# Expert weights spread over the partitions by DMAs from a memory row, in place of picking matmuls on TensorE

## The chip, the cores and the metric

The kernel runs on one core of a Trainium2 chip. The metric is the device time of one execution in microseconds (us); the median of three runs of the kernel before is 1187.12 us. The profile shown is of one execution of its own, whose time stands in the table below.

## The reference, cut to what matters

`x` and `ctx` are 128 sequences of 64 tokens of 128 numbers. The first layer adds cross attention with 16 heads to `x`; the second is a mixture of 8 experts, of which each token uses 4.

```python
x = x + xattn(layernorm(x), ctx, ctx, Wq, Wk, Wv)
...
routing_weights = softmax(einsum('bsd,de->bse', x, router_w))
topk_weights, topk_indices = top_k(routing_weights, 4)
topk_weights = topk_weights / sum(topk_weights)
h = gelu(einsum('bsd,edh->bseh', x, up_w))            # 8 experts, 512 hidden
expert_outputs = einsum('bseh,ehd->bsed', h, down_w)
output = sum(topk_weights * gathered expert_outputs)
x = x + output                                        # on layernorm(x) again
```

The kernel computes all 8 experts for every token and multiplies each output by its weight, which is zero for the four experts not chosen.

## The kernel before, in words

The tokens are cut into 16 groups (`G`) of 512 tokens (`TOK`), four tiles of 128 (`PAIRS`). The program is written as steps of 32 slots (`U`), one slot for each of the 4 hidden chunks (`CH`) of the 8 experts. In each slot of a step, every engine's instruction list holds first the piece of `experts(g)`, then that of `front(g + 2)` (projections of the group after next), then that of `back(g + 1)` (attention, norm and routing of the next group). `by_group` writes this order for all engines; nothing reorders it later, and semaphores alone tie the engines together. The last two steps lack the front, and the last one the back too.

In slot s TensorE (PE) makes the up product of chunk s into `p_u` (three matmuls, hi and lo parts) and the down product of chunk s - 3 (`LAG`) into `p_y[:, e % 2]`. ScalarE (ACT) applies the gelu, twice in some slots; VectorE (DVE) and GpSimd (POOL) make the hi and lo parts. After the last chunk of expert e, DVE multiplies `p_y` by the expert's weights (`weigh`, L845), and POOL adds the product to `acc` (`add`, L503).

The weights of a group are 512 numbers for each expert, and `weigh` needs expert e's row in all 128 partitions. DVE ends the routing in slot 31 (`w_sel` to `w_split`, L819 to L833: rank, normalise, split into hi and lo), PE turns the result in slot 2 (`W_TURN`, L1081), ACT copies it to `wT` (L594). Then for each expert PE multiplies `wT` by the constant `pick` (L1050, a 128x512 matmul that puts row e into every partition), ACT copies the result from PSUM to `wb` (L583), and DVE weighs. PE's pick stands in the slots with s % 4 == 1, ACT's copy in those with s % 4 == 2, DVE's product in those with s % 4 == 3, POOL's sum in those with s % 4 == 0.

Attention uses a layout with rows placed by DMAs. SP issues 16 DMAs of 64 KB for k in slot 11 (`K_MOVE`) and 16 for q in slot 18 (`Q_OUT + 1`), after DVE's `q_hi` and `q_lo` (L703, L706) of slot 17; all of them by `spread` (L328). Behind q, SP issues the next loads of x and c and four DMAs of v (L361, L355, L409). PE's first scores (L969) stand in slot 0 and wait for all of q (`q_placed`); the scores of tiles 1 to 3 stand in slots 3, 6 and 9, and each waits for DVE's subtraction of the maximum (`probs`, L753) one slot or so earlier. `turned_out` (L718) copies the turned probabilities in slot 12.

```python
def step(g, odd, with_experts, with_back, with_front):
    for slot in range(U):
        if with_experts: experts(g, odd, slot)
        if with_front:   front(g + 2, odd, slot)
        if with_back:    back(g + 1, 1 - odd, slot, with_front)
...
for b in range(2):
    for part in range(PARTS):
        row = 2 * PARTS * DH * s + PARTS * DH * b + DH * part
        to, src = rows_of(s, b, part, slice(row, row + DH))
        eng.dma_start(f32(to), f32(src[J*DH*s:J*DH*(s+1), b, :, :])).then_inc(placed, 16)
```

Of the kernel before, what the change touches and what calls it, by code (L numbers as in the profile page):

```python
# [18 lines left out]
def build(nc, x, ctx_in, wq, wk, wv, router_w, up_w, down_w, out):  # L19
# [67 lines left out]
    with ExitStack() as stack:  # L87
# [21 lines left out]
        pick = sb("pick", [P, E, P], F32R)  # L109
# [34 lines left out]
        wT = sb("wT", [P, TOK], F32R)  # L144
# [13 lines left out]
        w_round = sb("w_round", [P, PAIRS, E], F32R)  # L158
        w_split = sb("w_split", [P, PAIRS, 2, E])
# [6 lines left out]
        wb = sb("wb", [P, TOK])  # L166
# [30 lines left out]
        pick_ready = sem("pick_ready")  # L197
# [40 lines left out]
        round_done = sem("round_done")  # L238
        compared = sem("compared")
        wT_ready = sem("wT_ready")  # L240
        wb_made = sem("wb_made")
        wb_ready = sem("wb_ready")
# [21 lines left out]
        def raw_pick():  # L264

            return h_full[:, 2:4, :].rearrange("p a m -> p (a m)")

        def raw_down():

            return ((0, 2, prod[:].rearrange("p a m -> p (a m)")), (2, 4, h_full[:, 0:2, :].rearrange("p a m -> p (a m)")),  # L270
                    (4, 6, h_full[:, 2:4, :].rearrange("p a m -> p (a m)")), (6, 7, acc[:]), (7, 8, wb[:]))
# [74 lines left out]
        def _(sp):  # L346
# [16 lines left out]
            def front(g, odd, slot):  # L363
# [34 lines left out]
                if slot == V_MOVE:  # L398
# [12 lines left out]
                    if not begun(g):  # L411
                        sp.wait_ge(pick_ready, 1)
# [23 lines left out]
        def _(pool):  # L436
            sel = raw_pick().rearrange("p (e m) -> p e m", e=E)
            nc.gpsimd.memset(ident[:], 0.0).then_inc(pool_const, 1)
            nc.gpsimd.memset(earlier[:], 1.0).then_inc(pool_const, 1)
            nc.gpsimd.memset(sel, 0.0).then_inc(pool_const, 1)  # L440
            nc.gpsimd.memset(minus_half[:], -0.5)
            nc.gpsimd.memset(e_base[:], E_BASE).then_inc(pool_const, 1)
            pool.wait_ge(pool_const, 4)
# [6 lines left out]

            nc.gpsimd.affine_select(out=sel, in_=sel, compare_op=ALU.not_equal, fill=1.0, base=0,
                                    pattern=[[-1, E], [0, P]], channel_multiplier=1).then_inc(pool_const, 1)
            pool.wait_ge(pool_const, 7)
            nc.gpsimd.affine_select(out=sel, in_=sel, compare_op=ALU.not_equal, fill=1.0, base=-E,
                                    pattern=[[-1, E], [0, P]], channel_multiplier=1).then_inc(pool_const, 1)
# [68 lines left out]
        def _(act):  # L524
# [52 lines left out]
            def spread_weight(g, e):  # L577

                act.wait_ge(wb_made, E * g + e + 1)
                if e or begun(g):  # L580

                    act.wait_ge(prod_ready, E * g + e)
                nc.scalar.copy(wb[:], p_y[:, (e + 1) % 2, :]).then_inc(wb_ready, 1)  # L583

            def experts(g, odd, slot):
                if slot % CH == 2:
                    if slot > CH:
                        spread_weight(g, slot // CH - 1)
                    elif begun(g):
                        spread_weight(g - 1, E - 1)  # L590
                if slot == W_TURN + 1:

                    act.wait_ge(wT_turned, g + 1)
                    nc.scalar.copy(wT[0:2 * E, :], p_m[0:2 * E, :]).then_inc(wT_ready, 1)  # L594
# [11 lines left out]
            def drain(g):  # L606
                spread_weight(g - 1, E - 1)
# [5 lines left out]
        def _(dve):  # L613
# [15 lines left out]
            nc.vector.memset(f32(wT[:]), 0.0).then_inc(zeroed, 1)  # L629
            dve.wait_ge(pool_const, 8)  # L630
            nc.vector.tensor_copy(pick[:].rearrange("p e m -> p (e m)"), raw_pick()).then_inc(pick_ready, 1)
# [108 lines left out]
            def back(g, odd, slot, beside):  # L740
# [25 lines left out]
                if slot == NORM2 + 2 and not begun(g):  # L766
# [3 lines left out]
                    dve.wait_ge(pick_ready, 1)  # L770
                    dve.wait_ge(zeroed, 2)
# [15 lines left out]
                if slot == ROUTE + 1:  # L787
# [7 lines left out]
                    dve.wait_ge(route_step, 6 * g + 1)  # L795
# [19 lines left out]
                if slot == ROUTE + 7:  # L815
                    dve.wait_ge(powers, PAIRS * (g + 1))
                    dve.wait_ge(route_step, 6 * g + 2)
# [4 lines left out]
                    dve.wait_ge(route_step, 6 * g + 3)  # L822
                    nc.vector.tensor_reduce(w_sum[:], w_sel[:], AX.X, ALU.add).then_inc(route_step, 1)
                    dve.wait_ge(route_step, 6 * g + 4)
                    nc.vector.reciprocal(w_inv[:], w_sum[:]).then_inc(route_step, 1)
                    dve.wait_ge(route_step, 6 * g + 5)
                    nc.vector.tensor_tensor(w_norm[:], w_sel[:], w_inv[:].unsqueeze(2).broadcast_to([P, PAIRS, E]),
                                            ALU.mult).then_inc(route_step, 1)
                    dve.wait_ge(route_step, 6 * g + 6)
                    nc.vector.tensor_copy(w_round[:], w_norm[:]).then_inc(round_done, 1)  # L830
                    dve.wait_ge(round_done, g + 1)
                    nc.vector.tensor_copy(w_split[:, :, 0, :], f32(w_round[:]))
                    nc.vector.tensor_tensor(w_split[:, :, 1, :], w_norm[:], f32(w_round[:]), ALU.subtract).then_inc(weights_ready, 1)  # L833

            def weigh(g, e):

                dve.wait_ge(down_done, U * g + CH * (e + 1))
                dve.wait_ge(wb_ready, E * g + e + 1)
# [6 lines left out]
                nc.vector.tensor_tensor(prod[:, e % 2, :], p_y[:, e % 2, :], wb[:], ALU.mult).then_inc(prod_ready, 1)  # L845
# [29 lines left out]
            def drain(g):  # L875
                weigh(g - 1, E - 1)
# [6 lines left out]
        def _(pe):  # L883
            pe.wait_ge(w_loaded, 64)
            pe.wait_ge(pool_const, 5)
# [142 lines left out]
            def down(g, unit):  # L1028
# [3 lines left out]
                if c == 0 and (e or begun(g)):  # L1032

                    pe.wait_ge(wb_ready, E * g + e)
# [7 lines left out]

            def spread_weight(g, e):

                if e == 0:
                    pe.wait_ge(wT_ready, g + 1)
                if e or begun(g):

                    pe.wait_ge(prod_ready, E * g + e)
                nc.tensor.matmul(p_y[:, (e + 1) % 2, :], pick[:, e, :], wT[:], start=True, stop=True).then_inc(wb_made, 1)  # L1050

            def experts(g, odd, slot):
# [19 lines left out]
                if c == 1:  # L1072
                    if e:
                        spread_weight(g, e - 1)
                    elif not first:
                        spread_weight(g - 1, E - 1)
                if slot == W_TURN:

                    pe.wait_ge(weights_ready, g + 1)
                    for r in range(PAIRS):  # L1080
                        mm = nc.tensor.transpose(p_m[0:2 * E, r * P:(r + 1) * P],  # L1081
                                                 w_split[:, r, :, :].rearrange("p a e -> p (a e)"), ident[:])
# [4 lines left out]
            def drain(g):  # L1087
                for unit in range(U - LAG, U):
                    down(g - 1, unit)
                    if unit == U - 2:  # L1090
                        spread_weight(g - 1, E - 1)
# [28 lines left out]
```

## Time and profile before

| | |
|---|---|
| median of three runs | 1187.12 us (1186.71 to 1187.58) |
| the profiled execution, its own time | 1186.77 us |
| its span, first to last instruction | 1185.0 us |
| PE busy | 1103.7 us (93%) |
| DVE busy | 959.6 us (81%) |
| POOL busy | 702.3 us (59%) |
| ACT busy | 688.6 us (58%) |
| mean granted TensorE clock | 0.986 of full |
| DMA moved | 55.95 MB, mean 47 GB/s |

The time of a run is 1.8 us longer than the span of its instructions. Busy time on PE counts each matmul from its start to its modelled end; since matmuls overlap, the distance from one start to the next is shorter than the length of one. The DMA share is the busy share of the core's 16 DMA engines and can pass 1.0 where packets overlap. In tables of DMAs, SPq and ACTq are the issuing queues of SP and ACT: the time there is that of issuing, not of the transfer.

### The profile page before, as it was taken

How to read it: one execution, taken by the hardware profiler on the slowest of the kernel's cores; microseconds unless marked ns; L12 is line 12 of the kernel's file. 1: busy time of each engine (PE TensorE's matmuls, PEld its weight loads, DVE VectorE, ACT ScalarE, POOL GpSimd, SP SyncE). 2: the span in 40 equal slices, each digit the busy share in tenths (PEclk: the TensorE clock that was granted, in tenths of full speed). 3: DMA queues.
4: the chain of work that ended last, by engine and by line, in shares of the span. 5: the costliest groups of instructions: out<-in, count | busy, mean ns of one | idle time of the engine just before them, and what ended most of it. 6: DMA issues, size and time to landing. Idle time of an engine off the chain costs nothing.

```text
span 1185.0 us, 18686 instructions
## 1 busy us (share of the span) xinstructions
PE 1103.7 (93%) x5987; PEld 918.4 (78%) x5987; DVE 959.6 (81%) x1937; ACT 688.6 (58%) x1110; POOL 702.3 (59%) x559
## 2 busy tenths in 40 slices
PE   3466999999999999999999999999999999999997
PEld 2365878888887878888787888878788888878875
DVE  6465898887889888888888888888888888887876
ACT  2133666565666656556665755656575665666564
POOL 4125476664747566474756557485655748566683
PEclk9977999999999999999999999999999999999999
DMA  6954362624335262433527243352724345350000
GB/s 144 120 58 41 42 57 45 49 36 48 39 53 55 46 57 32 46 40 52 53 45 62 34 42 42 51 50 45 63 36 42 41 50 49 46 45 10 1 10 9
DMA packets 132927, 55.95 MB, mean 47 GB/s; under 512 B 86240, under 2 KB 131680, under 8 KB 132832
## 3 DMA queue, kind: packets, MB, share of 16 engines
q1 hardware_dynamic: 131872, 53.70, 39.1%
q0 software_dynamic: 384, 0.53, 0.6%
q10 hardware_dynamic: 576, 0.52, 0.3%
q8 instruction: 50, 0.82, 0.3%
q14 instruction: 45, 0.37, 0.2%
HBM read 12.78 MB, written 4.19 MB: 14 GB/s over the span
## 4 chain that ended last, share of the span: by engine, by line
PE 53%; DVE 14%; SPq 12%; DMA 9%; issue 6%; POOL 3%; ACT 1%; ACTq 0%; DVEq 0%; POOLq 0%
SPq L328 12%; DMA q_rows<-q_lo 9%; PE p_m L1003 8%; PE p_u L893 6%; PE p_y L893 5%; PE p_u L895 5%; PE p_u L894 5%; PE p_y L895 5%; PE p_y L894 5%; PE p_s L969 4%; PE p_s L985 4%; DVE probs L753 2%; DVE xn L666 2%; DVE h_hi L867 2%; PE p_y L1050 1%
## 5 line engine op out<-in xcount | busy, mean ns | idle before, releaser
L513 POOL TENSOR_TENSOR h_lo<-h_full,h_hi 128x512 fp32r<-128x512 f32 x256 | 345.0, 1353 | 272.2 <-DVE h_hi L867 249.4
L599 ACT ACTIVATE h_full<-p_u 128x512 f32<-128x512 f32 x512 | 307.3, 600 | 337.6 <-PE p_u L895 328.3
L870 DVE TENSOR_TENSOR h_lo<-h_full,h_hi 128x512 fp32r<-128x512 f32 x256 | 242.7, 954 | 41.3 <-ACT h_hi L604 37.8
L893 PE MATMUL p_u<-x_hi,up_hi 128*128 128x512 f32 x512 | 217.2, 424 | 0.0
L893 PE MATMUL p_y<-h_hi,dn_hi 128*128 128x512 f32 x512 | 205.3, 401 | 2.8 <-DVE h_lo L870 1.0
L895 PE MATMUL p_u<-x_hi,up_lo 128*128 128x512 f32 x512 | 202.2, 395 | 0.0
L894 PE MATMUL p_u<-x_lo,up_hi 128*128 128x512 f32 x512 | 201.7, 394 | 0.0
L895 PE MATMUL p_y<-h_hi,dn_lo 128*128 128x512 f32 x512 | 201.7, 394 | 0.0
L894 PE MATMUL p_y<-h_lo,dn_hi 128*128 128x512 f32 x512 | 201.1, 393 | 0.0
L867 DVE CAST h_hi<-h_full 128x512 fp32r<-128x512 f32 x272 | 132.7, 492 | 22.5 <-ACT h_full L599 20.3
L604 ACT ACTIVATE h_hi<-p_u 128x512 fp32r<-128x512 f32 x240 | 143.0, 596 | 0.0
L503 POOL TENSOR_TENSOR acc<-acc,prod 128x512 f32<-128x512 f32 x96 | 136.2, 1419 | 9.3 <-DVE prod L845 9.3
L493 POOL TENSOR_TENSOR expert_p<-e_base,logits 128x8 f32<-128x8 f32 x64 | 117.7, 1856 | 35.5 <-DVE logits L796 35.5
L1003 PEld LDWEIGHTS p_m<-v_rows,probsT 128*128 128x128 f32 x1024 | 121.8, 194 | 4.0 <-issue 2.7
L893 PEld LDWEIGHTS p_y<-h_hi,dn_hi 128*128 128x128 f32 x512 | 96.0, 188 | 37.1 <-issue 15.4
L1003 PE MATMUL p_m<-v_rows,probsT 128*128 128x36 f32 x1024 | 122.1, 287 | 2.2 <-DVE att L736 2.2
L895 PEld LDWEIGHTS p_y<-h_hi,dn_lo 128*128 128x128 f32 x512 | 96.1, 188 | 23.4
L895 PEld LDWEIGHTS p_u<-x_hi,up_lo 128*128 128x128 f32 x512 | 96.4, 188 | 22.8
L894 PEld LDWEIGHTS p_y<-h_lo,dn_hi 128*128 128x128 f32 x512 | 96.2, 188 | 21.0
L893 PEld LDWEIGHTS p_u<-x_hi,up_hi 128*128 128x128 f32 x512 | 97.3, 190 | 13.8
L894 PEld LDWEIGHTS p_u<-x_lo,up_hi 128*128 128x128 f32 x512 | 97.4, 190 | 13.5
L485 POOL TENSOR_TENSOR x<-x_in,att 128x128 f32<-128x128 f32 x64 | 35.2, 550 | 114.9 <-DVE att L736 114.8
(131 smaller groups left out, 1636.7 us busy)
## 6 DMA issues: line engine op xcount, KB each, us to landing
k_rows<-k_hi SPq DMA_DIRECT2D x124, 64.0 KB
k_rows<-k_lo SPq DMA_DIRECT2D x124, 64.0 KB
q_rows<-q_hi SPq DMA_DIRECT2D x124, 64.0 KB
q_rows<-q_lo SPq DMA_DIRECT2D x124, 64.0 KB
c_in<-in_ctx_dram SPq DMA_DIRECT2D x16, 256.0 KB, 9.2
x_in<-in_x_dram SPq DMA_DIRECT2D x16, 256.0 KB, 9.2
v_rows<-v_sb SPq DMA_DIRECT2D x64, 64.0 KB, 5.6
out_dram<-c_in SPq DMA_DIRECT2D x16, 256.0 KB, 5.3
```

What stands on the lines that cost most here:

```text
L328: eng.dma_start(f32(to), f32(src[J * DH * s:J * DH * (s + 1), b, :, :])).then_inc(placed, 16)
L493: nc.gpsimd.tensor_tensor(expert_p[:, r, :], e_base[:], logits[:, r, :], ALU.pow).then_inc(powers, 1)
L503: nc.gpsimd.tensor_tensor(acc[:], acc[:] if e >= 2 else prod[:, 0, :], prod[:, e % 2, :], ALU.add).then_inc(acc_ready, 1)
L513: nc.gpsimd.tensor_tensor(h_lo[:, slot % NH, :], h_full[:, slot % NH, :], f32(h_hi[:, slot % NH, :]), ALU.subtract).then_inc(h_lo_pool, 1)
L599: nc.scalar.activation(h_full[:, slot % NH, :], p_u[:, slot % 2, :], ACT.Gelu_apprx_tanh).then_inc(h_full_ready, 1)
L604: nc.scalar.activation(h_hi[:, slot % NH, :], p_u[:, slot % 2, :], ACT.Gelu_apprx_tanh).then_inc(h_hi_act, 1)
L867: nc.vector.tensor_copy(h_hi[:, slot % NH, :], h_full[:, slot % NH, :]).then_inc(h_hi_dve, 1)
L870: nc.vector.tensor_tensor(h_lo[:, slot % NH, :], h_full[:, slot % NH, :], f32(h_hi[:, slot % NH, :]), ALU.subtract).then_inc(h_lo_dve, 1)
L893: nc.tensor.matmul(out, lhs_hi, rhs_hi, start=start, stop=False)
L894: nc.tensor.matmul(out, lhs_hi, rhs_lo, start=False, stop=False)
L895: return nc.tensor.matmul(out, lhs_lo, rhs_hi, start=False, stop=stop)
L1003: mm = nc.tensor.matmul(p_m[:, t * w:(t + 1) * w], probsT[:, r % 2, t, :], vr[:, :, :, t], start=True, stop=True)
```

## The change

`wT` becomes 8 rows of full precision. ACT copies it in slot 3 as before; SP then, in slot 4, stores it to `w_dram` in device memory, waits for the store, and issues broadcast DMAs of the rows of experts 0 and 1 into `wb[:, 0]` and `wb[:, 1]`. The rows of experts 2 to 7 are issued by ACT in slots 11, 15, 19, 23, 27 and 31, each once the buffer has been read. Each of these DMAs writes 128 x 512 numbers, 256 KB. The picks, the copies to `wb`, the hi/lo split of the weights (three DVE operations) and the building of `pick` (on POOL and DVE, at the start) are gone. DVE's products move: experts 0 to 5 from slots 7, 11, 15, 19, 23, 27 to slots 9, 12, 17, 21, 25, 29, expert 6 from slot 31 to slot 1, expert 7 from slot 3 to slot 5. POOL's sums move by two slots too. PE's down product of expert e now waits for the product of e - 2.

```diff
-        wT = sb("wT", [P, TOK], F32R)
+        wT = sb("wT", [E, TOK])
+        w_dram = nc.dram_tensor("w_dram", [2, E, TOK], F32).ap()
-        wb = sb("wb", [P, TOK])
+        wb = sb("wb", [P, 2, TOK])
...
+            def spread_weight(g, odd, e):          # SP
+                if begun(g):
+                    sp.wait_ge(prod_ready, E * g + e - 1)
+                sp.dma_start(wb[:, e % 2, :], w_dram[odd, e:e + 1, :].broadcast_to([P, TOK])).then_inc(wb_loaded[e % 2], 16)
             def experts(g, odd, slot):
+                if slot == W_TURN + 2:
+                    sp.wait_ge(wT_ready, g + 1)
+                    sp.dma_start(w_dram[odd], wT[:]).then_inc(w_stored, 16)
+                    sp.wait_ge(w_stored, 16 * (g + 1))
+                    spread_weight(g, odd, 0)
+                    spread_weight(g, odd, 1)
...
-            sel = raw_pick().rearrange("p (e m) -> p e m", e=E)
-            nc.gpsimd.memset(sel, 0.0).then_inc(pool_const, 1)
-            nc.gpsimd.affine_select(out=sel, ...)
-            nc.gpsimd.affine_select(out=sel, ...)
...
-                if slot in (0, CH) and begun(g):       # POOL
+                if slot in (2, CH + 2) and begun(g):
                     add(g - 1, E - 2 + slot // CH)
-                if slot % CH == 0 and slot // CH >= 3:
+                if slot % CH == 2 and slot // CH >= 3:
                     add(g, slot // CH - 2)
...
-                nc.scalar.copy(wb[:], p_y[:, (e + 1) % 2, :]).then_inc(wb_ready, 1)
+            def spread_weight(g, odd, e):          # ACT
+                act.wait_ge(prod_ready, E * g + e - 1)
+                act.dma_start(wb[:, e % 2, :], w_dram[odd, e:e + 1, :].broadcast_to([P, TOK])).then_inc(wb_loaded[e % 2], 16)
             def experts(g, odd, slot):
-                if slot % CH == 2:
-                    if slot > CH:
-                        spread_weight(g, slot // CH - 1)
-                    elif begun(g):
-                        spread_weight(g - 1, E - 1)
+                if slot % CH == 3 and slot // CH >= 2:
+                    spread_weight(g, odd, slot // CH)
...
-                if slot % CH == 3:                      # DVE
-                    if slot > CH:
-                        weigh(g, slot // CH - 1)
-                    elif not first:
-                        weigh(g - 1, E - 1)
+                if slot == EXP:
+                    weigh(g, 1)
+                elif slot % CH == 1 and slot != EXP + 1:
+                    if slot > 2 * CH:
+                        weigh(g, slot // CH - 2)
+                    elif not first:
+                        weigh(g - 1, E - 2 + slot // CH)
...
-                if c == 0 and (e or begun(g)):          # PE
-                    pe.wait_ge(wb_ready, E * g + e)
+                if c == 0 and (e >= 2 or begun(g)):
+                    pe.wait_ge(prod_ready, E * g + e - 1)
...
-                nc.tensor.matmul(p_y[:, (e + 1) % 2, :], pick[:, e, :], wT[:], start=True, stop=True).then_inc(wb_made, 1)
```

On DVE, around the border of two steps of the middle (group 6's routing ends with `w_sel` to `w_split`; `row_max` and `probs` are those of tile 0, `prod` is `weigh`). Before:

```order
L845 TENSOR_TENSOR prod<-p_y,wb 128x512
L867 CAST h_hi<-h_full 128x512
L870 TENSOR_TENSOR h_lo<-h_full,h_hi 128x512
L819 SCALAR_TENSOR_TENSOR w_sel<-rank,expert_p 128x32
L823 TENSOR_REDUCE w_sum<-w_sel 128x4
L825 RECIPROCAL w_inv<-w_sum 128x4
L827 TENSOR_TENSOR w_norm<-w_sel,w_inv 128x32
L830 CAST w_round<-w_norm 128x32
L832 COPY w_split<-w_round 128x4x8
L833 TENSOR_TENSOR w_split<-w_norm,w_round 128x4x8
L749 TENSOR_REDUCE row_max<-p_s 128x16
L867 CAST h_hi<-h_full 128x512
```

and now:

```order
L853 CAST h_hi<-h_full 128x512
L856 TENSOR_TENSOR h_lo<-h_full,h_hi 128x512
L808 SCALAR_TENSOR_TENSOR w_sel<-rank,expert_p 128x32
L812 TENSOR_REDUCE w_sum<-w_sel 128x4
L814 RECIPROCAL w_inv<-w_sum 128x4
L816 TENSOR_TENSOR w_norm<-w_sel,w_inv 128x32
L740 TENSOR_REDUCE row_max<-p_s 128x16
L829 TENSOR_TENSOR prod<-p_y,wb 128x512
L853 CAST h_hi<-h_full 128x512
L744 TENSOR_TENSOR probs<-p_s,row_max 128x1024
```

The product of expert 6 has moved from ahead of `w_sel` to between `row_max` and `probs`, and the three operations behind `w_norm` are gone.

On ACT, from the copy of `x_hi` in slot 22 to slot 31, the same step. Now:

```order
L572 CAST x_hi<-p_t 128x512
L577 DMA wb<-w_dram 128x512
L592 ACTIVATE h_full<-p_u 128x512 x2
L597 ACTIVATE h_hi<-p_u 128x512
L592 ACTIVATE h_full<-p_u 128x512 x2
L597 ACTIVATE h_hi<-p_u 128x512
L577 DMA wb<-w_dram 128x512
L592 ACTIVATE h_full<-p_u 128x512 x2
L597 ACTIVATE h_hi<-p_u 128x512
L592 ACTIVATE h_full<-p_u 128x512 x2
L597 ACTIVATE h_hi<-p_u 128x512
L577 DMA wb<-w_dram 128x512
```

Where each of these DMAs stands there was, one slot earlier, a copy `wb<-p_y` (L583).

## Rows read from the trace of the kernel before

**Rows 1.** The page: chain that ended last, shares of the span.

```profile
PE 53%; DVE 14%; SPq 12%; DMA 9%; issue 6%; POOL 3%; ACT 1%; ACTq 0%; DVEq 0%; POOLq 0%
SPq L328 12%; DMA q_rows<-q_lo 9%; PE p_m L1003 8%; PE p_u L893 6%; PE p_y L893 5%; PE p_u L895 5%; PE p_u L894 5%; PE p_y L895 5%; PE p_y L894 5%; PE p_s L969 4%; PE p_s L985 4%; DVE probs L753 2%; DVE xn L666 2%; DVE h_hi L867 2%; PE p_y L1050 1%
```

**Rows 2.** Stretches: one step (us, busy us by engine, PEclk, DMA share, GB/s).

```profile
core 0: us, PE busy (x) PEld busy (x) DVE busy (x) ACT busy (x) POOL busy (x), PEclk, DMA share, GB/s
580.70:649.40 68.70, 67.63 (x374) 56.42 (x374) 58.33 (x121) 42.59 (x70) 42.95 (x34) 1.00 0.41 46
```

**Rows 3.** PE in order of time (start, us, line, tiles), slot 21.

```profile
562.32 0.39 PE L1050 MATMUL p_y<-wT,pick 128*128 128x512 f32 x1
562.55 0.39 PE L893 MATMUL p_u<-x_hi,up_hi 128*128 128x512 f32 x1
```

**Rows 4.** PE in order of time: first scores of two steps.

```profile
580.77 1.08 PE L969 MATMUL p_s<-k_rows,q_rows 128*128 128x128 f32 x8 [0.22 <-DMA q_rows<-q_lo]
649.58 1.08 PE L969 MATMUL p_s<-k_rows,q_rows 128*128 128x128 f32 x8 [0.42 <-DMA q_rows<-q_lo]
```

**Rows 5.** The chain of waits (start, us, what), slots 18 to 17.

```profile
570.62 10.01 DMA q_rows<-q_lo
...
602.59 1.21 DVE probs L753
603.80 0.60 DVE prod L845
...
608.78 1.14 DVE probsT L718
609.97 1.09 PE p_s L985 x8
...
622.80 0.23 PE p_y L1050
```

**Rows 6.** SP's queue in order of time: q, v, next k.

```profile
556.80 1.30 SPq L328 DMA_DIRECT2D q_rows<-q_hi  x2
...
569.48 2.80 SPq L328 DMA_DIRECT2D q_rows<-q_lo  x2
...
575.30 3.98 SPq L409 DMA_DIRECT2D v_rows<-v_sb  x4
599.50 0.67 SPq L328 DMA_DIRECT2D k_rows<-k_hi  x1
```

**Rows 7.** Stretches: loads, k from two queues, q (columns of rows 2).

```profile
8.00:13.00 5.00, 1.65 (x5) 1.22 (x6) 3.50 (x5) 0.59 (x1) 2.07 (x10) 1.00 1.04 361
16.00:26.00 10.00, 2.74 (x7) 1.55 (x7) 5.05 (x26) 4.09 (x2) 2.05 (x2) 1.00 0.51 65
564.00:572.00 8.00, 7.96 (x40) 6.18 (x39) 5.88 (x14) 4.65 (x10) 4.65 (x3) 1.00 0.70 53
```

**Rows 8.** DVE in order of time: step border, slot 9, slot 17.

```profile
583.85 0.18 DVE L830 CAST w_round<-w_norm 128x32 fp32r<-128x32 f32 x1
...
584.26 1.22 DVE L749 TENSOR_REDUCE row_max<-p_s 128x16 f32<-128x1024 f32 x1
...
599.45 1.23 DVE L749 TENSOR_REDUCE row_max<-p_s 128x16 f32<-128x1024 f32 x1 [0.71 <-PE p_s L969]
...
623.84 0.69 DVE L703 TENSOR_SCALAR q_hi<-p_t 128x512 fp32r<-128x512 f32 x1 [0.49 <-PE p_t L895]
```

**Rows 9.** The page: DMA issues (KB each, us from issue to landing).

```profile
x_in<-in_x_dram SPq DMA_DIRECT2D x16, 256.0 KB, 9.2
out_dram<-c_in SPq DMA_DIRECT2D x16, 256.0 KB, 5.3
```

**Rows 10.** POOL, DVE and PE in order of time: program start.

```profile
4.04 1.09 POOL L454 TENSOR_SCALAR_AFFINE_SELECT h_full<-h_full 128x1024 f32<-128x1024 f32 x1
...
6.67 2.94 DVE L625 CAST r_both<-r_raw 128x8 fp32r<-128x8 f32 x1
...
9.86 1.12 PE L899 MATMUL p_t<-ident,c_in 128*128 128x128 f32 x4 [4.82 <-DVE r_both L627]
```

More of the change, by code:

```diff
@@ L108, in build @@
         ident = sb("ident", [P, P])
-        pick = sb("pick", [P, E, P], F32R)
         earlier = sb("earlier", [P, E, E])
@@ L237, in build @@
         wT_turned = sem("wT_turned")
-        round_done = sem("round_done")
         compared = sem("compared")
         wT_ready = sem("wT_ready")
-        wb_made = sem("wb_made")
-        wb_ready = sem("wb_ready")
+        w_stored = sem("w_stored")
+        wb_loaded = [sem(f"wb_loaded_{k}") for k in (0, 1)]
         up_done = sem("up_done")
@@ L411, in front @@
                     if not begun(g):
-                        sp.wait_ge(pick_ready, 1)
+                        sp.wait_ge(w_turned, 1)
                         for e, end, raw in raw_down():
@@ L449, in _ @@
                                     pattern=[[1, E], [-1, E]], channel_multiplier=0).then_inc(pool_const, 1)
[L451 to L455, printed above, removed]
             nc.gpsimd.memset(f32(k_rows[:]), 0.0).then_inc(k_zeroed, 1)
@@ L575, in back @@
                     nc.scalar.copy(x2_hi[:, odd, :], p_t[:]).then_inc(x2_hi_ready, 1)
[L577 to L582, printed above, removed]
-                nc.scalar.copy(wb[:], p_y[:, (e + 1) % 2, :]).then_inc(wb_ready, 1)
-            def experts(g, odd, slot):
-                if slot % CH == 2:
-                    if slot > CH:
-                        spread_weight(g, slot // CH - 1)
-                    elif begun(g):
-                        spread_weight(g - 1, E - 1)
+            def spread_weight(g, odd, e):
+                act.wait_ge(prod_ready, E * g + e - 1)
+                act.dma_start(wb[:, e % 2, :], w_dram[odd, e:e + 1, :].broadcast_to([P, TOK])).then_inc(wb_loaded[e % 2], 16)
+            def experts(g, odd, slot):
+                if slot % CH == 3 and slot // CH >= 2:
+                    spread_weight(g, odd, slot // CH)
                 if slot == W_TURN + 1:
+                    if begun(g):
+                        act.wait_ge(w_stored, 16 * g)
                     act.wait_ge(wT_turned, g + 1)
-                    nc.scalar.copy(wT[0:2 * E, :], p_m[0:2 * E, :]).then_inc(wT_ready, 1)
+                    nc.scalar.copy(wT[:], p_m[0:E, :]).then_inc(wT_ready, 1)
                 act.wait_ge(up_done, U * g + slot + 1)
@@ L606, in drain @@
             def drain(g):
-                spread_weight(g - 1, E - 1)
+                pass
             by_group(act, front, back, experts, drain)
@@ L627, in _ @@
             nc.vector.tensor_tensor(r_both[:, 1], r_raw[:], f32(r_both[:, 0]), ALU.subtract).then_inc(w_split_done, 1)
-            nc.vector.memset(f32(wT[:]), 0.0).then_inc(zeroed, 1)
-            dve.wait_ge(pool_const, 8)
-            nc.vector.tensor_copy(pick[:].rearrange("p e m -> p (e m)"), raw_pick()).then_inc(pick_ready, 1)
+            dve.wait_ge(zeroed, 1)
             def split_up():
@@ L816, in back @@
                     dve.wait_ge(powers, PAIRS * (g + 1))
-                    dve.wait_ge(route_step, 6 * g + 2)
+                    dve.wait_ge(route_step, 5 * g + 2)
                     nc.vector.scalar_tensor_tensor(out=w_sel[:].rearrange("p r e -> p (r e)"), in0=rank[:].rearrange("p r e -> p (r e)"),
@@ L844, in weigh @@
                     dve.wait_ge(acc_ready, (E - 1) * g)
-                nc.vector.tensor_tensor(prod[:, e % 2, :], p_y[:, e % 2, :], wb[:], ALU.mult).then_inc(prod_ready, 1)
+                nc.vector.tensor_tensor(prod[:, e % 2, :], p_y[:, e % 2, :], wb[:, e % 2, :], ALU.mult).then_inc(prod_ready, 1)
             def residual(g, odd):
@@ L875, in drain @@
             def drain(g):
+                weigh(g - 1, E - 2)
                 weigh(g - 1, E - 1)
@@ L884, in _ @@
             pe.wait_ge(w_loaded, 64)
-            pe.wait_ge(pool_const, 5)
+            pe.wait_ge(pool_const, 4)
             for i in range(3):
```

42 lines of the change are left out of this document (9 added, 33 removed).

## The prediction, made before the changed kernel had run

> **What bounds the kernel now.** The page comes first. The chain that ended last is PE for half of the span, but a fifth of it is SP issuing q (12%) and the last q transfer (9%) [rows 1]. In one step of the middle PE is busy for 67.6 of 68.7 us, DVE for 58.3, ACT for 42.6 [rows 2]. Read alone, that says: take work from PE, gain it all. PE in order of time corrects two things. A pick takes 0.39 us but the next matmul starts 0.23 us after it [rows 3], so eight picks a step are worth 8 x 0.23 = 1.85 us, and all 128 of them 29.6 us. And PE does wait, for 0.2 to 0.4 us, once a step: at the first scores, for the last q transfer [rows 4]. So PE and the q transfers end together. The chain of waits shows which stretch of a step belongs to whom [rows 5]:
> - Slots 18 to 31, 24 us: SP issues 16 q DMAs, the first at 556.80, the last at 570.62, and that one lands 10.01 us later, at 580.63 [rows 5, 6]. The chain runs here and not through PE.
> - Slots 0 to 10, 21.5 us: PE, back to back.
> - Slots 10 to 12, 7.4 us: DVE, from `probs` at 602.59 through one product (0.60) to `probsT`, for which PE waits until 609.97 [rows 5].
> - Slots 13 to 17, 14 us: PE and DVE in turn (scores turned, divided), then PE, up to `q_hi` at 623.84 [rows 8].
>
> **The change, part by part, in one step.** All moves are taken against this execution.
>
> *Picks.* Three of the eight (slots 21, 25, 29) lie beside the q transfers: PE reaches the scores 0.7 us earlier and waits longer, worth nothing. The one of slot 13 lies beside the DVE stretch, worth nothing. Those of slots 1, 5 and 9 are worth 3 x 0.23 = 0.7 us. That of slot 17 is worth 0.23 to PE, but the product of expert 2 now stands on DVE ahead of `q_hi`, 0.60 us where DVE waited 0.49 [rows 8]: `q_hi` starts some 0.1 us later than before. Sum: -0.7 + 0.1 = -0.6 us.
>
> *Products two slots later.* In slots 10 to 12 DVE still has one product (slot 12 for slot 11), so that stretch stays. At the border the product of expert 6 now stands between `row_max` and `probs` of tile 0, +0.60, and the three operations of the hi/lo split before it go, 583.85 to 584.26, -0.41 [rows 8]: the second scores are 0.2 us later by DVE, which a late first score hides. In slot 9 the moved product fills a wait of 0.71 us for PE [rows 8]. POOL keeps two sums in slots 0 to 7, behind other neighbours; its low parts come at most one operation later than now, still ahead of their down product. Taken as 0; if that cover went, PE would wait for one operation of POOL a step, about the 1.1 us of the one in [rows 10].
>
> *ACT.* Eight copies a step go and six DMA issues come. SP's issues into an unfilled queue take 0.65 us apiece [rows 6], and as ACT is idle for 26 us of a step [rows 2] nothing hangs on it. The new wait in ACT, for a product that DVE makes two slots before, is over when ACT comes to it. Behind it would be the gelu, then PE.
>
> *SP.* Between the v issues (over at 579.3) and k (599.50) SP has 20 us free [rows 6]. The store, the wait for it, the two broadcasts and their wait for DVE's product of slot 5 go there. `wT` is ready at about 587, DVE needs expert 0's row in slot 9, at about 599. A store of 256 KB lands in 5.3 us and a load of 256 KB in 9.2 us [rows 9], the latter behind a full queue; with an empty one both are shorter, and 12 us suffice. Bounds: 0, and 5.3 + 9.2 - 12 = 2.5 us a step. I take 0, because the queues are empty from 584 on.
>
> *The DMA traffic.* This is the term that decides. 128 broadcasts of 256 KB are 33.5 MB on top of 56. Two fall into slots 4 to 10, where nothing else moves (k begins in slot 11); those of experts 4, 5 and 6 are issued in slots 19, 23 and 27, in the middle of the q transfers, from another queue but on the same 16 DMA engines. The q transfers move 53 GB/s at a share of 0.70 [rows 7], with a full queue: SP's issue intervals grow from 0.65 to 1.24 us [rows 6]. Is there room beside them? k from SP and ACT together at the start moved 65 GB/s, 16 DMAs of 64 KB in about the time that one queue needs [rows 7]: two queues gave no more than one. So I let a broadcast take its own time out of q's. Large rows, from memory to all partitions, as in the broadcasts, moved at 361 GB/s when alone [rows 7]: 262 KB in 0.73 us. Three of them: 3 x 0.73 = 2.2 us later for the last q, all of it on the chain. The lower bound is 0, if they fit into the share of 0.30 that q leaves; the upper one is the slowest stream here, 53 GB/s, 5 us each, 15 us a step. I take 0.73 since that row is nearest in packet size and direction.
>
> The Trainium skill (DMA: Bandwidth & Descriptors, Anatomy of one DMA) fits a software-issued DMA as 2.0 us fixed plus bytes over 436 GB/s, of which the first part does not occupy the engines: 0.60 us for a broadcast, and 1.8 us a step by it, a sum 5 us lower. These broadcasts are hardware-issued, and the row goes before the page.
>
> Per step: +2.2 - 0.6 = +1.6 us. There are 14 steps with q transfers and experts together: +22.4 us.
>
> *The ends.* At the start PE's first turn waits 4.82 us for DVE's `r_both` [rows 10], of which one copy of 8 columns took 2.94 us, until POOL's large memsets (the next after the operation of 4.04) ended. POOL loses three operations ahead of those, about 1 us each [rows 10], so that copy ends near its start at 6.67, and `r_both` comes 2.3 us earlier: -2.3 (0 to -2.6). The step before the last has no q: two picks and the split, about -0.6. The last step is nearly PE alone; some six picks on its chain, -1.3. Its last broadcast is issued 4 us before the product that needs it: 0. Together -4.2.
>
> **Sum:** 1186.77 + 22.4 - 4.2 = 1205.0 us. The profiled execution lies 0.35 us below the median, too little to correct for.
>
> **The rivals.**
> - *Hidden broadcasts, faster.* They slip into what q leaves free and q lands as before. For it: q's share is only 0.70, and while input and v transfers ran together the share passed 1. Against: q's queue is full and the two queues of k did not add up. Then a step gains 0.4 us (slots 5 and 9; slot 1 is given back at the border and the rest ties): -5.6 - 4.2, 1177 us. The sign turns at a delay of 0.9 us a step, 0.3 for each broadcast; below it this rival holds. Chance 0.26.
> - *PE is the only bound.* All 128 picks count: 1186.8 - 29.6 = 1157 us. For it: the busy share. Against: the q wait is there in ten steps already, and cannot shrink when PE gets faster. 0.03.
> - *Broadcasts slower than loads.* All 128 packets of one DMA read the same 2 KB. If that halves their rate, a broadcast takes 1.46 us: 3 x 1.46 = 4.4 a step, 14 x (4.4 - 0.6) = 53, 1235 us. No row shows such a read; the same result comes if the row of expert 0 is late by its bound. The Trainium skill (DMA: Bandwidth & Descriptors, Latency and other measured facts) has streams that step through memory in lock step fall from 207 to 103 GB/s, which is the same factor; no row here shows it. 0.15.
> - *The forecast,* 1191 to 1215 (delays of 1.2 to 2.9 us a step; 2.9 if expert 7's DMA of slot 31 catches the late q too): 0.56.
>
> **Numbers.** No change within 0.2% (2.4 us, what a measurement here can tell) needs a delay within 0.2 us of 0.9: 0.07, taken from the forecast's and the hidden rival's edges. Faster 0.27, slower 0.66. The range reaches from the hidden case at 1176 to 1228, inside the slow broadcasts; outside are the PE case and the slower half of the third. By cases slower, the forecast's own range is 1191 to 1215.
>
> **What would show it.** PE's wait at the first scores grows from 0.4 to about 3 us in 14 steps (step period 68.8 to 70.4); the last q lands 12 us after its issue and SP's issue intervals of q pass 1.3 us on average; PE busy falls by the picks; the wait for `r_both` falls to some 2.5 us; waits of `prod` for `wb` stay near 0. If the q wait stays at 0.4 us the hidden rival is right. If DVE waits for `wb`, or q lands more than 4 us later, it is the third. A growing wait of ACT or PE elsewhere would mean that I misread the slack of ACT, POOL or DVE.

## The result, and the profile after

| | before | after |
|---|---|---|
| median of the runs compared | 1187.15 us | 1200.4 us (1197.58 to 1202.35) |
| ratio of times, 95% interval | | 1.011 (1.0086 to 1.0133) |
| the profiled execution, its own time | 1186.77 us | 1199.04 us |
| its span | 1185.0 us | 1197.3 us |

The change makes the kernel 1.1% slower; the forecast was 1205.0. The page of the changed kernel, in the order of rows 1 and with its busy times, its DMA traffic and the landing times of the broadcasts:

```profile
PE 1097.4 (92%) x5859; PEld 911.4 (76%) x5859; DVE 950.0 (79%) x1887; ACT 618.0 (52%) x982; POOL 693.6 (58%) x556
...
DMA packets 151614, 89.76 MB, mean 75 GB/s; under 512 B 88416, under 2 KB 133856, under 8 KB 151520
...
PE 40%; SPq 18%; DVE 15%; DMA 13%; issue 6%; POOL 5%; ACT 1%; ACTq 1%; DVEq 0%; POOLq 0%
...
wb<-w_dram ACTq DMA_DIRECT2D x96, 256.0 KB, 6.6
wb<-w_dram SPq DMA_DIRECT2D x32, 256.0 KB, 3.1
```

Every engine is less busy, and the kernel is slower. What grew is SP's issuing (12% to 18% of the chain) and the last q transfer (9% to 13%). The waits of PE (us in total, times, longest) say the same:

```profile
PE p_s L956 <- DMA q_rows<-q_lo: 45.6, 16, 4.9
...
PE p_y L880 <- POOL h_lo L510: 9.0, 18, 1.0
```

Before, PE waited for q in 10 places, 24.2 us in total, of which 20.8 were the two of the start. Now the two of the start are 9.6 us together (4.64 and 4.91), and the 14 steps wait for 36 us, 0.2 to 3.7 each, where they waited for 3.4. The chain of waits of one step border, where rows 5 have 10.01 us for the transfer:

```profile
851.65 11.66 DMA q_rows<-q_lo
863.30 0.14 issue
863.44 1.08 PE p_s L956 x8
864.52 0.39 PE p_u L880
864.91 0.43 PE p_u L881
865.34 0.43 PE p_u L882
...
868.22 0.23 PE p_y L880
868.45 0.23 PE p_y L881
```

The 16 q DMAs take 15.25 us from the first issue (836.40) to the last, against 13.82 in rows 6, and the last one takes 1.65 us longer to land. And then a thing that no step of before shows: behind the wait the matmuls start every 0.43 us and not every 0.23 (this distance from start to start is called the pitch below), until 868.2. Two stretches of the same kernel (columns of rows 2) name it:

```profile
863.40:868.40 5.00, 4.96 (x19) 4.13 (x20) 3.37 (x4) 0.74 (x2) 1.46 (x2) 0.66 0.34 80
868.40:873.40 5.00, 5.00 (x32) 4.22 (x31) 2.34 (x3) 3.08 (x7) 3.59 (x3) 1.00 0.02 5
```

The granted clock is 0.66 of full on average in the first, which 3.4 us at the lower of the two levels (1.2 GHz) and the rest at 2.4 GHz make, and 1.00 in the second. The engine had waited 3.67 us for q just before. The kernel before has such a stretch too, but only at its start, around the wait of 10.6 us for the second group's q:

```profile
95.00:104.00 9.00, 3.71 (x13) 3.35 (x14) 3.48 (x8) 0.34 (x1) 2.07 (x2) 0.50 0.90 87
```

**Where the time went.** I read the start of the first scores of each step in the trace, and cut a step into three: from the first q issue to the first scores (q path), from these to the second scores (border), and from there to the next q issue (the rest, slots 3 to 18). Means over the 14 steps from the second first-scores to the last:

| us a step | q path | border | rest | period |
|---|---|---|---|---|
| before | 23.95 | 6.38 | 38.32 | 68.64 |
| after | 25.93 | 7.25 | 37.17 | 70.34 |
| difference | +1.98 | +0.87 | -1.15 | +1.70 |

14 x 1.70 = +23.8 us. The second first-scores stand at 91.66 instead of 100.29, so the start gives 8.6 back, and the end behind the last first-scores 2.9: 23.8 - 8.6 - 2.9 = +12.3, the difference of the spans.

### The profile page after: what moved, and what is told of

It reads as the page before. It is cut to its first block, busy times and chain, and to the rows that moved or that the text cites. A ratio compares the mean times of both kernels' runs of the same rounds, so it can differ in the third digit from the quotient of the medians.

```text
span 1197.3 us, 18277 instructions
## 1 busy us (share of the span) xinstructions
PE 1097.4 (92%) x5859; PEld 911.4 (76%) x5859; DVE 950.0 (79%) x1887; ACT 618.0 (52%) x982; POOL 693.6 (58%) x556
## 4 chain that ended last, share of the span: by engine, by line
PE 40%; SPq 18%; DVE 15%; DMA 13%; issue 6%; POOL 5%; ACT 1%; ACTq 1%; DVEq 0%; POOLq 0%
SPq L320 18%; DMA q_rows<-q_lo 13%; PE p_m L990 7%; PE p_s L956 5%; PE p_u L880 4%; PE p_u L882 4%; PE p_u L881 4%; PE p_s L972 4%; PE p_y L880 3%; PE p_y L882 3%; PE p_y L881 3%; DVE h_hi L853 2%; POOL h_lo L510 2%; DVE probs L744 2%; DVE prod L829 2%
## 5 line engine op out<-in xcount | busy, mean ns | idle before, releaser
L510 POOL TENSOR_TENSOR h_lo<-h_full,h_hi 128x512 fp32r<-128x512 f32 x256 | 349.2, 1367 | 308.2 <-DVE h_hi L853 293.5
L856 DVE TENSOR_TENSOR h_lo<-h_full,h_hi 128x512 fp32r<-128x512 f32 x256 | 214.2, 837 | 39.0 <-ACT h_hi L597 35.5
L881 PE MATMUL p_u<-x_lo,up_hi 128*128 128x512 f32 x512 | 205.8, 402 | 0.0
L881 PE MATMUL p_y<-h_lo,dn_hi 128*128 128x512 f32 x512 | 204.8, 400 | 0.0
L853 DVE CAST h_hi<-h_full 128x512 fp32r<-128x512 f32 x272 | 167.0, 614 | 25.0 <-ACT h_full L592 15.9
L880 PEld LDWEIGHTS p_y<-h_hi,dn_hi 128*128 128x128 f32 x512 | 98.0, 191 | 51.9 <-issue 23.8
L500 POOL TENSOR_TENSOR acc<-acc,prod 128x512 f32<-128x512 f32 x96 | 129.3, 1347 | 7.4 <-DVE prod L829 7.2
L990 PEld LDWEIGHTS p_m<-v_rows,probsT 128*128 128x128 f32 x1024 | 127.0, 201 | 3.0 <-issue 1.7
L990 PE MATMUL p_m<-v_rows,probsT 128*128 128x36 f32 x1024 | 127.1, 293 | 1.3 <-DVE att L727 1.3
L956 PEld LDWEIGHTS p_s<-k_rows,q_rows 128*128 128x128 f32 x496 | 67.3, 202 | 59.9 <-issue 52.7
L956 PE MATMUL p_s<-k_rows,q_rows 128*128 128x128 f32 x496 | 68.4, 284 | 47.4 <-DMA q_rows<-q_lo 45.6
```

What stands on the lines that cost most here:

```text
L500: nc.gpsimd.tensor_tensor(acc[:], acc[:] if e >= 2 else prod[:, 0, :], prod[:, e % 2, :], ALU.add).then_inc(acc_ready, 1)
L853: nc.vector.tensor_copy(h_hi[:, slot % NH, :], h_full[:, slot % NH, :]).then_inc(h_hi_dve, 1)
L856: nc.vector.tensor_tensor(h_lo[:, slot % NH, :], h_full[:, slot % NH, :], f32(h_hi[:, slot % NH, :]), ALU.subtract).then_inc(h_lo_dve, 1)
L880: nc.tensor.matmul(out, lhs_hi, rhs_hi, start=start, stop=False)
L881: nc.tensor.matmul(out, lhs_hi, rhs_lo, start=False, stop=False)
L956: mm = nc.tensor.matmul(pair_bank(g, r)[:, j // 4, j % 4 * S * SEQ:(j % 4 + 1) * S * SEQ], q_rows[:, j, r, :], k_rows[:, j, :, r, :], star ...
```

## The experiments

The comparison is made on the parts of a step above, taken in the same way from each kernel's trace; times stand beside them.

**Which broadcasts cost.** Four kernels cut some broadcasts of the changed one to 16 rows of 256 bytes and leave the rest as it is. The products of these experts then use stale weights; the instructions and their order stay the same.

```diff
-                act.dma_start(wb[:, e % 2, :], w_dram[odd, e:e + 1, :].broadcast_to([P, TOK])).then_inc(wb_loaded[e % 2], 16)
+                rows, cols = (16, 64) if e in (4, 5, 6) else (P, TOK)
+                act.dma_start(wb[0:rows, e % 2, 0:cols], w_dram[odd, e:e + 1, 0:cols].broadcast_to([rows, cols])).then_inc(wb_loaded[e % 2], 16)
```

The tuple is (4, 5, 6), then (4, 6), (7,) and (2, 3).

> The changed kernel with the broadcasts of experts 4, 5 and 6 (issued in slots 19, 23, 27, amid the q transfers) cut to 16 rows of 256 bytes; their products then use stale weights, all else stays. If these three take their time out of q's (my theory): the last q transfer lands 24 us after the first issue again (27 in the changed kernel), PE waits 0.5 to 1.3 us for it in place of 2 to 3.7, no stretch of half clock follows, the step is about 68.3 us in place of 70.3, and the kernel takes 1170 to 1175 us. If the loss comes from the moved products on DVE and POOL, or from ACT issuing DMAs: the step stays near 70 us and the time at 1195 or above.

> As the run with three small broadcasts, but the one of expert 5 (slot 23) whole again. If each takes its own share of time: q lands about 0.7 to 1.0 us later than with three small ones, 1177 to 1186 us. If only the pile-up of several transfers costs: no later than with three small ones, 1170 to 1175.

> The changed kernel with only the broadcast of expert 7 (slot 31) cut to 16 rows of 256 bytes; its product uses stale weights. If it catches the late q transfers, as a fourth: q waits shrink by up to 0.7 us and 1188 to 1195 us result. If it starts too late to reach them: as the changed kernel, 1196 to 1203.

> The changed kernel with the broadcasts of experts 2 and 3 (slots 11 and 15, outside q's transfers) cut to 16 rows of 256 bytes; the weights of these two experts are then mostly stale numbers in both buffers. Theory 1 (a broadcast costs only where q's transfers are on their way): no change, step period 70.2 to 70.5 us, 1196 to 1202 us. Rival (each of the broadcasts costs, also beside the k transfers of slot 11): 0.5 us a step or more for the two, 1192 us or less.

| | q path | border | rest | period | time, us |
|---|---|---|---|---|---|
| experts 4, 5, 6 small | 23.80 | 6.44 | 37.28 | 67.51 | 1161.74, ratio 0.9785 (0.977 to 0.980) |
| experts 4, 6 small | 24.23 | 6.87 | 37.22 | 68.32 | 1173.26, one run |
| expert 7 small | 25.41 | 7.25 | 37.18 | 69.84 | 1191.78, one run |
| experts 2, 3 small | 25.93 | 7.27 | 37.17 | 70.36 | 1199.35, one run |
| after | 25.93 | 7.25 | 37.17 | 70.34 | 1200.4 |

Three broadcasts beside q are worth 2.83 us a step, 39 us in all; one of the three alone 0.81; that of expert 7, which catches the last q transfers, 0.50; the two outside nothing. Without the three, no border is longer than 7.0 us, matmuls behind the first scores keep their pitch, and the granted clock from 105 to 1150 us is 1.00, where the changed kernel has 0.98 from 105 to 1190. (The mean over a whole execution does not show this: it is 0.986 in the kernel before, whose steps are at 1.00 too, because of its start and end.) So 2.13 of the 2.83 us is transfer and 0.81 is clock, with 0.11 back in the rest.

**Traffic without the change.** Nothing of the change but three DMAs of the same size, on ACT's queue in the same slots of the kernel before, into a buffer that is idle there (two waits that guard this buffer are cut from the diff):

```diff
+                if slot in (19, 23, 27) and g < G - 2:
+                    act.wait_ge(av_done, PAIRS * (g + 2))
+                    if g or slot > 19:
+                        act.wait_ge(spare_loaded, 16 * (3 * g + (slot - 19) // 4))
+                    act.dma_start(probsT[:, 0, 0:4, :], x.rearrange("n s d -> (n s d)").rearrange("(r c m) -> r c m", c=4, m=P)[0:1, :, :].broadcast_to([P, 4, P])).then_inc(spare_loaded, 16)
```

The second kernel reads `[0:P, :, :]`, 128 rows, in place of the row `[0:1, :, :]` broadcast.

> The kernel before with nothing but traffic added: in slots 19, 23 and 27 of 14 steps ACT issues a DMA of 256 KB that copies one 2 KB row of memory to all 128 partitions of a buffer that is idle there; nothing reads it. Theory 1 (what the change loses is this traffic, which q's transfers wait for): the step period goes from 68.64 to 71.0 to 71.8 us (0.8 us for each DMA, and some more where PE's wait passes 3 us and its clock falls), the time to 1220 to 1232 us. Theory 2 (the loss has to do with other parts of the change, products and waits on PE, DVE and ACT): the period stays within 0.3 us of 68.64, 1183 to 1192 us.

> As the run before it, but each DMA copies 128 different rows of 2 KB of x. Theory 1 (it is bytes to the partitions that count): the same step period as with one row, within 0.2 us, so 71.0 to 71.8 us and 1220 to 1232 us. Theory 3 (128 reads of the same row are slower than reads of different rows): a period shorter by 0.7 us or more than with one row, at or below 70.5 us, 1213 us or less.

| | q path | border | rest | period | time, us |
|---|---|---|---|---|---|
| before | 23.95 | 6.38 | 38.32 | 68.64 | 1187.3 |
| + three copies of one row | 25.32 | 7.43 | 38.29 | 71.04 | 1220.29, one run |
| + three times 128 rows | 25.86 | 7.89 | 38.28 | 72.03 | 1234.86, one run |

The traffic alone makes the loss, in the same two parts (2.40 us a step, of which 1.37 in the q path and 1.05 in the border), and the rest of the step does not feel it. Different rows cost 0.99 us a step more than the same row, so both theories missed the second run: one expected no difference, the other the opposite one. The rival of my prediction, that 128 reads of one row are slower than other reads, does not hold here; why different rows are slower stays open.

**The start.** The kernel before, with the pick constant built on POOL behind the zeroing of `k_rows` and `v_rows`, and DVE's copy of it moved to the first `TURN_X` slot:

```diff
-            nc.gpsimd.memset(sel, 0.0).then_inc(pool_const, 1)
...
-            nc.gpsimd.affine_select(out=sel, in_=sel, compare_op=ALU.not_equal, fill=1.0, base=0,
-                                    pattern=[[-1, E], [0, P]], channel_multiplier=1).then_inc(pool_const, 1)
...
             nc.gpsimd.memset(f32(k_rows[:]), 0.0).then_inc(k_zeroed, 1)
             nc.gpsimd.memset(v_rows[:], 0.0).then_inc(v_zeroed, 1)
...
+            nc.gpsimd.memset(sel, 0.0).then_inc(pool_const, 1)
+            pool.wait_ge(pool_const, 6)
+            nc.gpsimd.affine_select(out=sel, in_=sel, compare_op=ALU.not_equal, fill=1.0, base=0,
+                                    pattern=[[-1, E], [0, P]], channel_multiplier=1).then_inc(pool_const, 1)
...
+                if slot == TURN_X and g == 0:
+                    dve.wait_ge(pool_const, 8)
+                    nc.vector.tensor_copy(pick[:].rearrange("p e m -> p (e m)"), raw_pick()).then_inc(pick_ready, 1)
```

> The kernel before with one thing moved: POOL builds the picking constant behind the zeroing of k and v rows instead of ahead of it, and DVE copies it later. The steps are as before (68.6 us). If the start of the changed kernel (first scores at 42.1 in place of 50.4 us, second group's at 91.7 in place of 100.3) came from POOL's shorter start: the same gain here, 1178 to 1180 us. If only the 2.7 us at DVE's copy of the router weights come from it and the other 5.6 us from something else in the change: 1184.5.

Measured: 1179.36 us (1178.8 to 1180.17), ratio 0.9933 (0.992 to 0.9945); first scores at 42.10 instead of 50.38, second 92.00 instead of 100.29, period 68.70. The start of the changed kernel has nothing else in it, then: the same first scores at 42.08. How 2.7 us at POOL become 8.3 shows in SP's queue and in the rate of the DMAs. Before:

```profile
15.62 0.81 SPq L328 DMA_DIRECT2D k_rows<-k_hi  x1
...
29.24 7.54 SPq L328 DMA_DIRECT2D q_rows<-q_hi  x2
36.82 6.10 SPq L328 DMA_DIRECT2D q_rows<-q_lo  x2
...
22.00:27.00 5.00, 2.12 (x6) 1.36 (x6) 4.10 (x17) 3.85 (x2) 1.02 (x1) 1.00 0.57 66
```

and after:

```profile
12.88 0.80 SPq L320 DMA_DIRECT2D k_rows<-k_hi  x1
...
26.55 1.60 SPq L320 DMA_DIRECT2D q_rows<-q_hi  x2
28.19 1.97 SPq L320 DMA_DIRECT2D q_rows<-q_lo  x2
...
16.00:21.00 5.00, 1.57 (x5) 1.20 (x6) 1.81 (x8) 1.91 (x2) 0.00 (x0) 1.00 0.53 160
22.00:23.70 1.70, 0.16 (x1) 0.00 (x0) 1.46 (x4) 1.18 (x1) 0.90 (x1) 1.00 0.00 0
```

The k moves start 2.7 us earlier, but so does q (first issue at 23.76 instead of 26.43), so the distance between them has not changed. What has is the rate of k: 65 GB/s before [rows 7], 66 in the stretch above (columns of rows 2), and 160 now; in the kernel with the later pick it is 161. The same 16 DMAs from the same two queues are done before q begins, where before they ran on beside q until about 32 us. q's issue then runs at 0.8 to 1.0 us each instead of being held for 7.54 and 6.10 us, and the first scores start 18.3 us after q's first issue instead of 23.95. Why k moves 2.4 times as fast when it starts earlier is open.

**A version with both gains.** Broadcasts only for experts 0 to 3, whose DMAs go in slots 4 to 15; picks and copies as before for experts 4 to 7, the products of these in their old slots; the pick constant built late. `w_norm` is turned beside the two halves of the weights and stored from there.

```diff
-                    if e:
+                    if e >= 5:
                         spread_weight(g, e - 1)
...
+                if slot in (11, 15):
+                    fetch_weight(g, odd, slot // CH)
...
-                nc.tensor.matmul(p_y[:, (e + 1) % 2, :], pick[:, e, :], wT[:], start=True, stop=True)
+                nc.tensor.matmul(p_y[:, (e + 1) % 2, :], pick[0:2 * E, e - 4, :], wT[0:2 * E, :], start=True, stop=True)
```

> A mixed version, the whole computation: broadcasts from memory for experts 0 to 3 only, whose DMAs go in slots 4 to 15, outside q's transfers; picks on PE and copies on ACT as before for experts 4 to 7, three of which lie in slots in which q's transfers set the pace; products of experts 0, 1, 2 in slots 9, 12, 17, of 3 to 7 in their old slots; and the pick constant built behind the zeroing of the rows, as in the run with the later pick. Theory 1 (the change's loss is the broadcasts beside q, its gains are the shorter start and the picks on PE's own stretches): first scores at 42 us, no PE wait over 1.2 us for q, step period 67.6 to 68.2 us, time 1161 to 1171 us, faster than both kernels. Rival (the gain of the run with three small broadcasts came from the missing picks of slots 21, 25 and 29 and the missing copies too): period 68.5 us or more, 1175 us or more, no better than the kernel before with the later pick.

1185.79 us, ratio 0.999 (0.998 to 0.9999): the theory's time missed by 15 us, and the result lies where the rival put it, though q is waited for in no step. The q path is 25.02, ended by PE. PE in order of time at the pick of slot 21 shows one cause, to be held against rows 3:

```profile
564.80 0.50 PE L1085 MATMUL p_y<-wT,pick 16*128 16x512 f32 x1
565.23 0.50 PE L928 MATMUL p_u<-x_hi,up_hi 128*128 128x512 f32 x1
565.57 0.39 PE L929 MATMUL p_u<-x_lo,up_hi 128*128 128x512 f32 x1
```

I had let the pick read only the 16 rows that are not zero. In the chain of waits this pick and the matmul behind it take 0.43 us each, where both took 0.23. The next kernel puts the 128 rows back, with zeros below row 16, and changes nothing else; the one after it also returns the product of expert 2 and its sum to their old slots, 15 and 16.

```diff
-                nc.tensor.matmul(p_y[:, (e + 1) % 2, :], pick[0:2 * E, e - 4, :], wT[0:2 * E, :], start=True, stop=True)
+                nc.tensor.matmul(p_y[:, (e + 1) % 2, :], pick[:, e - 4, :], wT[:], start=True, stop=True)
```

```diff
-                if slot in (9, 12, 17):
-                    weigh(g, (9, 12, 17).index(slot))
+                if slot in (9, 12):
+                    weigh(g, (9, 12).index(slot))
...
-                    if slot >= 19:
+                    if slot >= 15:
                         weigh(g, slot // CH - 1)
```

> The mixed version again, with one edit: the picks read all 128 rows of pick and wT (zeros below row 16), as in the kernel before, and not 16 rows. In the mixed run a pick and the matmul behind it had starts 0.43 us apart each, where 128 rows give 0.23. Theory 1 (the 16-row form costs PE 0.4 us a pick, 1.6 us a step, and that alone hid the gain): pitch of pick and next matmul back to 0.23 us, q path 23.8 to 24.3 us, step period 67.5 to 68.0 us, time 1163 to 1172 us. Rival (the slots 17 to 19, where DVE has the products of experts 2 and 3 close together and PE waits for h_lo, hold it back): pitch back to 0.23, but a period of 68.4 us or more, 1176 us or more.

> The same with the product of expert 2 in slot 15 in place of slot 17, and its sum in slot 16, the places they have in the kernel before. Theory 1: PE's wait for h_lo of about 0.5 us once a step goes; as q's transfers set the pace of slots 18 to 31 by then, little of it shows: period 67.3 to 67.8 us, time 1160 to 1169 us. Rival (these slots hold it back): 0.6 us a step or more shorter than the run before it. If the row of expert 2 comes too late for slot 15, prod waits for wb and the time is longer than in the run before it.

| | q path | border | rest | period | time, us |
|---|---|---|---|---|---|
| 16 rows | 25.02 | 6.84 | 37.21 | 69.07 | 1185.79, ratio 0.999 |
| 128 rows | 24.27 | 6.66 | 37.21 | 68.14 | 1172.99, ratio 0.9876 (0.9861 to 0.9891) |
| and product of 2 in slot 15 | 23.94 | 6.47 | 38.66 | 69.06 | 1187.19, ratio 1.0011 |

The same place with 128 rows:

```profile
564.78 0.39 PE L1086 MATMUL p_y<-wT,pick 128*128 128x512 f32 x1
565.01 0.39 PE L929 MATMUL p_u<-x_hi,up_hi 128*128 128x512 f32 x1
565.24 0.39 PE L930 MATMUL p_u<-x_lo,up_hi 128*128 128x512 f32 x1
```

The loads of the weights into TensorE (PEld) show where the time goes, with 16 rows:

```profile
564.80 0.18 PEld L1085 LDWEIGHTS p_y<-wT,pick 16*128 16x128 f32 x1 [0.36 <-issue]
565.23 0.19 PEld L928 LDWEIGHTS p_u<-x_hi,up_hi 128*128 128x128 f32 x1 [0.24 <-issue]
```

and with 128:

```profile
564.55 0.19 PEld L1086 LDWEIGHTS p_y<-wT,pick 128*128 128x128 f32 x1
```

With 128 rows the load runs 0.23 us ahead of its matmul (564.55 and 564.78), beside the matmul before it. With 16 rows it starts only with its own matmul's record (564.80 both), and so does the load of the matmul behind it (565.23). A load of 0.19 us that overlaps nothing is about what each of the two is longer by.

This is the fastest whole kernel here, 1.2% below before. Its period is 0.14 us above the theory's band and its time 1 us above: three picks in the q path gave 0.75 us of the 1.2 expected. PE has no wait there but one for DVE's `h_lo`, which grew from 7.5 to 14.0 us in 16 places (0.46 to 0.87 us in a step of the middle): the rival's place, at a smaller size. Taking the product of expert 2 back to slot 15 removes that wait (the q path is 23.94 again, as in the kernel before) and loses more: 1.45 us in the rest of the step, so theory and rival both missed. DVE in order of time shows why:

```profile
541.07 0.69 DVE L879 TENSOR_TENSOR prod<-p_y,wb 128x512 f32<-128x512 f32 x1 [2.91 <-POOL acc L520]
```

It is not the row of expert 2 that is late; the product needs the buffer that POOL's first sum reads, and that sum, behind the product of expert 1 in slot 12, now stands in slot 14. 16 such waits sum to 45.3 us. Three of the 14 steps have besides a stretch of 3.4 us at the lower clock there, behind a wait of PE of only 1.15 us, which is about 0.2 of the mean. Products that come late for experts 0 and 1 pull the later ones with them.

## Why the prediction came near, step by step

*Which stretch ends last: held.* q's transfers and PE end a step together: without the picks of slots 21, 25 and 29 and with three small broadcasts the q path is 23.80, only 0.15 below that of before. That the pick of slot 13 is worth nothing was not tried by itself. PE waited for q in 8 of the 14 steps of before, and not once in every step, as I wrote; the two others of the ten places are at the start. The PE-only rival (1157) and the hidden rival (1177) are out: the step period rose.

*Price of three broadcasts beside q, 2.2 us a step: the size held, its working only in part.* Against the kernel before, the q path grew by 1.46 us with expert 7 small (25.41 - 23.95) and by 1.98 with all four that meet q. Against the kernel with three small ones, whose PE reaches the scores earlier, the three are worth 2.13. That expert 7's DMA catches q too stood in the forecast only as its upper edge; it does, 0.50 us. The row I took, 0.73 us each [rows 7], is near the 0.71 that this makes for one of three, but one added alone costs less in the q path: 0.43 for expert 5 and 0.52 for expert 7. The estimate by the Trainium skill's fit (DMA: Bandwidth & Descriptors, Anatomy of one DMA), 0.60, would have been 0.3 us a step below the measured 2.13. My argument for charging the full time, that two queues gave no more than one (k at 65 GB/s, rows 7), does not stand: the same k moves went at 160 GB/s in the changed kernel. That the price came out near is in this part luck. The single broadcast of expert 5 costs 0.43 in the q path and 0.43 more in the border, where three of its 13 steps have the slow pitch.

*Where the delay shows: missed in its form.* I expected SP's issue intervals to pass 1.3 us on average. From 836.40 to 851.65 for 15 of them they are 1.02, against 0.92 before. The last one lands after 11.66 against 10.01; I had put 12 there. Over the 14 steps the issuing of q grew more than what follows it: from first to last issue 14.16 us became 15.52, and from the last issue to the scores 9.79 became 10.41. PE's busy time did not fall by the picks either: 6.3 us (1103.7 to 1097.4) and not 29.6, in part because matmuls at the lower clock count longer; in the kernel with three small broadcasts it is 1085.7.

*Slots 0 to 17, -0.6 us: undersized.* The rest of the step lost 1.15 (1.04 with three small broadcasts). Part of it lies in slots 10 to 12, which I had held to stay as they were: from the start of the last `probs` to that of `probsT` there are 6.09 us before (534.01 to 540.10) and 5.48 in the kernel with three small broadcasts (518.48 to 523.96), with the same number of operations on DVE. They have other lengths: `h_lo` 1.66 us before and 0.69 there, the second `h_hi` the other way, 1.14 there where the two of before took 0.75 together, and the four `xn` 1.48 and 1.11. PE's waits for `probsT` fell from 10.1 us to 3.7. What changes these lengths was not tried by itself, so it stays open.

*The clock: missed altogether.* The border's 0.87 us a step, 12 us in all, comes from matmuls at the lower clock behind PE's longer wait. I had priced a wait by its length alone, though the start of the kernel before shows matmuls at this pitch. With the border, three broadcasts cost 2.83 us a step, and not 2.2.

*The ends, -4.2 us: missed.* Measured -8.6 at the start and -2.9 at the end. I took only the wait of `r_both` from the start, 2.3 us; that wait did fall from 4.8 to 2.2, and `r_both`'s copy from 2.94 to 0.16. But the same three operations also stood ahead of the zeroing of `k_rows`, for which the k moves wait. I had left out who waits for the memsets themselves.

*POOL, taken as 0: nearly.* PE now waits for POOL's `h_lo` 18 times, 9.0 us in total, 0.5 a wait. It is within the 1.1 us that I had put on the cover's loss, and it is not nothing.

*The broadcasts of slots 4 to 15, taken as free: held.* SP's two land after 3.1 us, no product waits for its row (the longest wait ahead of one in the steps is 0.8 us, for ACT), and two of ACT's made small change nothing.

*Reads of one row slow: refuted.* Here 128 reads of the same row cost less than 128 different ones, 71.04 against 72.03 us a step. The Trainium skill (DMA: Bandwidth & Descriptors, Latency and other measured facts) has its fall from 207 to 103 GB/s for different rows at a pitch of 512 KiB and of 4 MiB, which is another case than one row; no run here has such a pitch.

The sum, 1205.0, came within 6 us of the profiled 1199.04 because misses of both signs met, which is luck. Over 14 steps the border adds 12.2 us that were not in it (0.87 each), the rest gives 7.7 more than taken (1.15 for 0.6), q's path 3.1 (1.98 for 2.2), and the ends 7.3 (11.5 for 4.2): 12.2 - 7.7 - 3.1 - 7.3 = -5.9.

## What to carry to other kernels

Before traffic is added, look at what is in flight in its slots, and not at the mean load: the same 256 KB cost nothing in slots 11 and 15 and 0.5 to 0.9 us a step in slots 19 to 31. Work taken from a busy engine pays only in the stretches that this engine ends, so a mixed version (new way where the engine is bound, old way where a transfer is) beat both kernels. And of an operation at the start that goes, ask everything that was queued behind it: three operations of 1 us each on POOL, moved behind the zeroing, were worth 8 of the 14 us that the best version gained.

## What the runs showed of the hardware

- A wait of PE can cost more than its length. In steps of the changed kernel all eight borders behind a wait of 3.15 us or more took 7.6 to 9.0 us, and those behind 2.01 us or less 6.0 to 6.7 (left out is the first border of the table, 6.92 behind 4.91 us, which still lacks most down products). The length of the wait is not the whole of it: in the kernel with traffic alone, borders behind waits of 1.5 to 2.5 us took 7.8 too, and in the one with experts 4 and 6 small a wait of 1.62 us was followed by 7.57 and one of 1.63 by 6.04. What makes the difference was not tried.
- A matmul of 16 rows between matmuls of 128 is slower than one of 128: 0.43 us for it and 0.43 for the next, against 0.23 and 0.23, at the full clock; the loads of both are not hidden behind the matmul ahead. With four in a step the difference was 0.93 us a step, 13 us in all.
- The load of 128 different rows of 2 KB costs q's transfers more than the broadcast of one, by 0.54 us a step in the q path for three of them.
- The 16 DMAs of k at the start, from two queues, moved 65 GB/s in one kernel and 160 in two others, in which they start 2.7 us earlier.
